# Keeping all of x in SBUF and loading the block-diagonal operand from another queue

**Profile.** The page is one execution under the profiler, slowest core; times in us unless marked ns, Lnnn a source line. Parts: engine busy times, 40 slices in busy tenths (PEclk is TensorE's granted clock), DMA queues, the critical chain, the costliest instruction groups (busy, mean ns, idle before and its releaser), DMA issues.

```text
span 170.2 us, 3203 instructions
## 1 busy us (share of the span) xinstructions
PE 155.8 (92%) x1372; PEld 123.5 (73%) x1372; DVE 66.8 (39%) x125; ACT 56.1 (33%) x93; POOL 13.3 (8%) x19
## 2 busy tenths in 40 slices
PE   6999999999402999999999999999999999999992
PEld 5643445999302999943588888999999998888881
DVE  0919400570007829189999000057585800000000
ACT  3266666665400255610000000075665561000001
POOL 8104000000002020020003000000202000000000
PEclk9999999999955599999999999999999999999999
DMA  4997999699579989668194000001233006819001
GB/s 169 347 362 186 236 274 330 188 344 373 159 245 266 303 265 322 213 131 204 46 353 132 0 4 0 0 0 56 75 90 99 0 4 131 196 42 364 10 0 62
DMA packets 17454, 28.00 MB, mean 165 GB/s; under 512 B 1504, under 2 KB 9952, under 8 KB 16992
## 3 DMA queue, kind: packets, MB, share of 16 engines
q1 hardware_dynamic: 17440, 27.79, 53.7%
HBM read 17.30 MB, written 10.49 MB: 163 GB/s over the span
## 4 chain that ended last, share of the span: by engine, by line
PE 81%; SPq 9%; DMA 6%; issue 2%; ACT 0%; POOL 0%; POOLq 0%
PE acc_ps L651 16%; PE t_ps L616 15%; PE acc_ps L655 8%; PE t_ps L626 7%; PE te_ps L640 6%; PE acc_ps L665 4%; SPq L229 4%; PE t_ps L576 3%; PE t_ps L592 3%; PE acc_ps L552 3%; PE t_ps L559 3%; DMA xb<-x_dims 2%; PE t_ps L597 2%; PE acc_ps L662 2%; PE t_ps L584 2%; SPq L235 2%
## 5 line engine op out<-in xcount | busy, mean ns | idle before, releaser
L616 PE MATMUL t_ps<-xb,z 128*128 128x128 f32 x256 | 34.3, 290 | 9.8 <-issue 9.8
L616 PEld LDWEIGHTS t_ps<-xb,z 128*128 128x128 f32 x256 | 31.6, 200 | 12.9 <-issue 12.5
L488 ACT ACTIVATE t<-t_ps 128x512 f32<-128x512 f32 x32 | 19.1, 597 | 59.8 <-PE t_ps L616 59.8
L405 DVE TENSOR_TENSOR z<-x 128x384 f32<-128x384 f32 x16 | 8.9, 555 | 64.2 <-PE t_ps L628 34.6
L651 PE MATMUL acc_ps<-t,v 128*128 128x256 f32 x128 | 28.2, 381 | 0.0
L651 PEld LDWEIGHTS acc_ps<-t,v 128*128 128x128 f32 x128 | 24.2, 190 | 4.2 <-issue 1.0
L418 DVE TENSOR_TENSOR z<-x 128x1024 f32<-128x1024 f32 x16 | 19.4, 1212 | 0.0
L628 PE MATMUL t_ps<-xb,z 128*64 128x64 f32 x256 | 19.1, 231 | 0.0
L626 PE MATMUL t_ps<-xb,z 128*64 128x64 f32 x256 | 19.1, 231 | 0.0
L626 PEld LDWEIGHTS t_ps<-xb,z 128*64 128x64 f32 x256 | 16.9, 143 | 2.0 <-issue 0.2
L338 POOL COPY xe<-x 128x512 f32<-128x512 f32 x8 | 8.8, 1096 | 116.6 <-DMA xb<-x_dims 116.6
(11 more groups left out here) (71 smaller groups left out, 125.4 us busy)
## 6 DMA issues: line engine op xcount, KB each, us to landing
d_te<-te SPq DMA_DIRECT2D x4, 768.0 KB, 8.1
w_sb<-w SPq DMA_DIRECT2D x8, 256.0 KB, 5.2
x<-x_dims SPq DMA_DIRECT2D x8, 256.0 KB, 4.8
xb<-x_dims SPq DMA_DIRECT2D x32, 64.0 KB, 3.9
v<-d_row SPq DMA_DIRECT2D x1, 2048.0 KB, 8.6
gram<-d_te SPq DMA_DIRECT2D x2, 1024.0 KB, 6.0
d_row<-te SPq DMA_DIRECT2D x4, 256.0 KB, 3.3
d_flip<-te SPq DMA_DIRECT2D x4, 256.0 KB, 3.2
```

Of the source, the lines that this page charges most:

```text
L488: act.activation(t1[:, :, at:at + QUAD_B], t1_ps[quad % 3][:, :].rearrange("p (b h) -> p h b", h=FIELDS), ACT.Copy).then_inc(t1_copied, 1)
L616: last = pe.matmul(t1_ps[quad % 3][:, i * P:(i + 1) * P], z1[r][:, g, :], xb[u % 2][:, :, first + g, :], start=True, stop=True)
```

**Old kernel.**

| | before |
|---|---|
| time, median of 3 (lowest to highest) | 172.66 us (172.46 to 172.91) |
| the profiled execution: time / span | 171.94 / 170.2 us |
| busy: TensorE / VectorE / ScalarE / GpSimd | 155.8 / 66.8 / 56.1 / 13.3 us |
| mean granted TensorE clock | 0.958 |
| chain of waits: TensorE / SyncE's queue / DMA / issue | 81% / 9% / 6% / 2% |
| moved by DMA | 28.00 MB, 165 GB/s over the span |
| TensorE's only long idle time | 9.8 us, before a `t_ps` product of `cubes` (L616) |
| loads of x / of xb | 8 of 256 KB, 4.8 us to landing / 32 of 64 KB, 3.9 us |
| v1 from d_row1 / v2 from d_row2 | 2048 KB, 8.6 us / 1024 KB, 5.7 us |

**Reference program.**

```python
def _L0_rec_ref(inputs, W0, W1):
    b, n, k = inputs.shape
    x = inputs
    res = []
    for W in (W0, W1):                     # W0: (32*32, 128), W1: (32*128, 128)
        prev = x.shape[1]
        z = jnp.einsum('bhd,bmd->bhmd', inputs, x).reshape(b, n * prev, k)
        x = jnp.einsum('bpd,pj->bjd', z, W)
        res.append(x)
    out = jnp.sum(jnp.concatenate(res, axis=1), axis=-1)
    return out                             # (512, 256)
```

**Change tried.** x becomes one tile of all rounds, loaded in four parts of four rounds (512 KB each), two of them at the start and two behind all loads of v. xb has one round per buffer and four buffers, loaded by four DMA issues a round from GpSimd's queue. xe has one round per buffer and is copied by ScalarE, two rounds ahead, in place of GpSimd. The stores of the across products stand ahead of load_rows1; load_flips1 stands ahead of the extra stores and load_extra behind load_flips2. ve and moved_e lie in w_cross, and add_extra comes after the other additions. The zeros for d_flip1 come from out_sb.

```diff
-        x = [sb(f"x{r}", [P, UNIT_GROUPS, FIELDS]) for r in range(2)]
-        xe = [sb(f"xe{r}", [P, UNIT_GROUPS, X_COLS]) for r in range(2)]
-        xb = [sb(f"xb{r}", [P, GROUP_B, UNIT_GROUPS, FIELDS]) for r in range(2)]
+        x = sb("x", [P, OCTS * OCT, FIELDS])
+        xe = [sb(f"xe{r}", [P, OCT, X_COLS]) for r in range(2)]
+        xb = [sb(f"xb{r}", [P, GROUP_B, OCT, FIELDS]) for r in range(RING)]
...
+            def load_x(n):
+                groups = slice(n * PART_OCTS * OCT, (n + 1) * PART_OCTS * OCT)
+                cols = slice(groups.start * FIELDS, groups.stop * FIELDS)
+                sp.dma_start(x[:, groups, :].rearrange("p g f -> p (g f)"), x_dims[:, cols]).then_inc(x_loaded[n], 16)
...
-            load_rows1()
             for half in range(HALVES):
                 store_across(half)
             for half in range(HALVES):
                 store_across_flips(half)
+            load_rows1()
+            load_flips1()
             store_extra()
-            load_extra()
-            load_x(2)
-            load_flips1()
-            load_x(3)
             load_rows2()
             load_flips2()
+            load_extra()
             sp.dma_start(w_rows_sb[:, :, :].rearrange("p k j -> p (k j)"), w0_rows).then_inc(w_rows_loaded, 16)
-            load_x(4)
+            for n in range(2, X_PARTS):
+                load_x(n)
             store_te(0)
-            for u in range(5, UNITS):
-                load_x(u)
...
-            for u in range(UNITS):
-                pool.wait_ge(x_loaded[u % 2], 16 * X_LOADS * (u // 2 + 1))
-                if u >= 2:
-                    pool.wait_ge(te_done, UNIT * (u - 1))
-                pool.tensor_copy(xe[u % 2][:, :, 0:FIELDS], x[u % 2][:, :, :]).then_inc(xe_copied, 1)
+            for o in range(OCTS):
+                r = o % RING
+                cols = slice(o * OCT * FIELDS, (o + 1) * OCT * FIELDS)
+                if o < RING:
+                    pool.wait_ge(xb_cleared, o + 1)
+                else:
+                    pool.wait_ge(te_done, o - RING + 1)
+                for b in range(GROUP_B):
+                    rows = slice(b * DIMS, (b + 1) * DIMS)
+                    pool.dma_start(xb[r][rows, b, :, :].rearrange("p g f -> p (g f)"), x_dims[rows, cols])\
+                        .then_inc(xb_loaded[r], 16)
...
-                if o % UNIT == 0:
-                    dve.wait_ge(x_loaded[u % 2], 16 * X_LOADS * (u // 2 + 1))
+                if o % PART_OCTS == 0:
+                    dve.wait_ge(x_loaded[o // PART_OCTS], 16)
...
             for o in range(2, CHUNK_OCTS + 1):
                 products(o)
-                if o == 4:
-                    add_extra()
             for n in range(NATURAL1 + NATURAL2):
                 add_natural(n)
                 if n > 0:
                     add_flipped(n - 1)
             add_flipped(NATURAL1 + NATURAL2 - 1)
+            add_extra()
...
+            def copy_x(o):
+                if o % PART_OCTS == 0:
+                    act.wait_ge(x_loaded[o // PART_OCTS], 16)
+                if o >= 2:
+                    act.wait_ge(te_done, o - 1)
+                act.activation(xe[o % 2][:, :, 0:FIELDS], x[:, o * OCT:(o + 1) * OCT, :], ACT.Copy).then_inc(xe_copied, 1)
...
             for i in range(STAGED):
                 copy_staged(i)
+                if i in (ACROSS - 1, ACROSS):
+                    copy_x(i - ACROSS + 1)
...
                 copy_t1(o, 1)
                 copy_t2(o)
                 copy_te(o)
+                if o + 2 < OCTS:
+                    copy_x(o + 2)
...
-                if o % UNIT == 0:
-                    pe.wait_ge(x_loaded[u % 2], 16 * X_LOADS * (u // 2 + 1))
+                r, rb = o % 2, o % RING
+                pe.wait_ge(xb_loaded[rb], 16 * GROUP_B * (o // RING + 1))
```

More of the change, by code:

```diff
@@ L18 @@
 OCTS = BATCH // (OCT * GROUP_B)
-UNIT = 2
-UNITS = OCTS // UNIT
-UNIT_GROUPS = UNIT * OCT
+X_PARTS = 4
+PART_OCTS = OCTS // X_PARTS
+RING = 4
 CHUNKS = 2
@@ L43, with quads2_kernel @@
 HJ = FIELDS * J
-def early_kernel(nc, x_dims, w0_turned, w0_rows, w1, out):
+def quads2_kernel(nc, x_dims, w0_turned, w0_rows, w1, out):
     with ExitStack() as ctx:
@@ L65, in early_kernel @@
         v2 = sb("v2", [P, HALF, J])
-        ve = sb("ve", [P, SLOTS_EACH, J])
         flip1 = sb("flip1", [P, FIELDS, J])
         flip2 = sb("flip2", [P, HALF, J])
-        moved_e = sb("moved_e", [P, SLOTS_EACH, J])
         near_stage = t1[:, 0:2 * PIECES, :].rearrange("p (s h) n -> p s (h n)", s=PIECES)
@@ L81, in early_kernel @@
         w_cross = sb("w_cross", [P, FIELDS, FIELDS])
+        ve = w_cross[:, HALF:FIELDS, :].rearrange("p v h -> p (v h)").rearrange("p (k j) -> p k j", j=J)
+        moved_e = w_cross[:, 0:HALF, :].rearrange("p v h -> p (v h)").rearrange("p (k j) -> p k j", j=J)
         w_cross_flip = sb("w_cross_flip", [P, BLOCKS, FIELDS, FOUR])
@@ L107, in early_kernel @@
         w_rows_loaded = sem("w_rows_loaded")
-        x_loaded = [sem(f"x_loaded{r}") for r in range(2)]
+        x_loaded = [sem(f"x_loaded{n}") for n in range(X_PARTS)]
         zeros_made = sem("zeros_made")
@@ L111, in early_kernel @@
         xb_cleared = sem("xb_cleared")
+        xb_loaded = [sem(f"xb_loaded{r}") for r in range(RING)]
         w_cross_made = sem("w_cross_made")
@@ L149, in early_kernel @@
         xe_copied = sem("xe_copied")
-        X_LOADS = 1 + GROUP_B
         Z1_OPS = 3
@@ L159, in _ @@
         def _(sp):
-            def load_x(u):
-                r = u % 2
-                if u >= 2:
[L163 to L172, removed]
+            def load_x(n):
+                groups = slice(n * PART_OCTS * OCT, (n + 1) * PART_OCTS * OCT)
+                cols = slice(groups.start * FIELDS, groups.stop * FIELDS)
+                sp.dma_start(x[:, groups, :].rearrange("p g f -> p (g f)"), x_dims[:, cols]).then_inc(x_loaded[n], 16)
             def load_w1(k):
@@ L184, in clear_flips @@
             def clear_flips():
-                sp.wait_ge(xb_cleared, 1)
-                zeros = xb[0][0:FIELDS, 1:3, :, :].rearrange("p b g f -> p (b g f)").rearrange("p (n j) -> p n j", j=J)
+                sp.wait_ge(zeros_made, 1)
+                zeros = out_sb[0:FIELDS, :, :].rearrange("p k b -> p (k b)").rearrange("p (n j) -> p n j", j=J)
                 for r in (3, 6):
-                    sp.dma_start(near_flips[:, :, r * J:(r + 1) * J], zeros).then_inc(flips_cleared, 16)
+                    for n in range(2):
+                        half = slice(n * 4, (n + 1) * 4)
+                        sp.dma_start(near_flips[:, half, r * J:(r + 1) * J], zeros).then_inc(flips_cleared, 16)
             def store_near_rows():
@@ L239, in load_extra @@
                 sp.wait_ge(near_stored, 16 * NEAR_STORES)
-                sp.dma_start(ve[:, :, :].rearrange("p h j -> p (h j)"),
+                sp.dma_start(ve.rearrange("p h j -> p (h j)"),
                              d_extra.rearrange("e (s k) j -> (e s) (k j)", s=SLOT_GROUPS)).then_inc(ve_loaded, 16)
-                sp.dma_start(moved_e[:, :, :].rearrange("p h j -> p (h j)"),
+                sp.dma_start(moved_e.rearrange("p h j -> p (h j)"),
                              d_square.rearrange("c n (s k) j -> (c n s) (k j)", s=SLOT_GROUPS)).then_inc(ve_loaded, 16)
@@ L253, in load_flips1 @@
                 sp.wait_ge(far_stored, 16 * PIECES)
-                sp.wait_ge(flips_cleared, 16 * 2)
+                sp.wait_ge(flips_cleared, 16 * 4)
                 sp.dma_start(flip1[:, :, :], d_flip1.rearrange("h r j -> r h j")).then_inc(moved1_loaded, 16)
@@ L331, in _ @@
                 pool.memset(w_cross[:, own, own], 0.0).then_inc(w_cross_cleared, 1)
-            for r in range(2):
+            for r in range(RING):
                 pool.memset(xb[r][:, :, :, :], 0.0).then_inc(xb_cleared, 1)
-            for u in range(UNITS):
-                pool.wait_ge(x_loaded[u % 2], 16 * X_LOADS * (u // 2 + 1))
-                if u >= 2:
-                    pool.wait_ge(te_done, UNIT * (u - 1))
-                pool.tensor_copy(xe[u % 2][:, :, 0:FIELDS], x[u % 2][:, :, :]).then_inc(xe_copied, 1)
+            for o in range(OCTS):
[9 more added lines that the diff above has]
+                        .then_inc(xb_loaded[r], 16)
         @block.vector
@@ L393, in products @@
             def products(o):
-                u, r = o // UNIT, o % 2
-                groups = slice((o % UNIT) * OCT, (o % UNIT + 1) * OCT)
-                xs = x[u % 2][:, groups, :].rearrange("p g f -> p (g f)")
-                if o % UNIT == 0:
-                    dve.wait_ge(x_loaded[u % 2], 16 * X_LOADS * (u // 2 + 1))
+                r = o % 2
+                xs = x[:, o * OCT:(o + 1) * OCT, :].rearrange("p g f -> p (g f)")
+                if o % PART_OCTS == 0:
+                    dve.wait_ge(x_loaded[o // PART_OCTS], 16)
                 if o >= 2:
@@ L421, in products @@
                 corners = xs.rearrange("p (g n i) -> p g i n", g=OCT, i=4)[:, :, 0:4:3, :]
```

(26 more changed lines are left out.)

**Predicted.** TensorE was taken as busy except for one hole, which would move to 60 to 69 us, awaiting part 2 of x: 3.7 us won less 2.8 is 1 us, plus any earlier landing, leaning to 171.0 us, range 165.5 to 174.

**After the run.** Run time went up by 1.4%.

| kernel | median (lowest to highest) | ratio to before, 95% interval |
|---|---|---|
| before, beside the changed kernel | 172.56 us (171.76 to 172.91, 4 runs) | |
| changed | 174.62 us (174.12 to 175.97, 4 runs) | 1.0138 (1.0072 to 1.0205) |

The changed kernel is slower by 1.4%. Forecast was 171.0 us, with a range of 165.5 to 174.

What follows compares the result with a forecast made beforehand.

Steps and rivals of the forecast that it cites:

- the old hole: TensorE in the old kernel, 44 to 54 us: 0.43 us of work, third x tile queued behind all stores; with slow round 12.6 us.
- the hole moves: TensorE before the raw-weight products: idle from 60 to 69 us, as ScalarE's copies and VectorE's products(8) need part 2 early.
- the landing of part 2, put at 67 us: SyncE's queue: x for rounds 8 to 11 estimated in SBUF at 67 us, end of ScalarE's copies at 69.
- the old kernel's load with as many bytes ahead of it: Load x(4) in the old kernel: some 18.5 MB before it, landed at 72.9 us; starting point for part 2's landing.
- the forecast's own sum: Raw-weight products' start: 72.7 - 69 = 3.7 us won, less a slow stretch worth 2.8, is 1 us.
- its term for the clock: TensorE after the moved hole: clock falls as before, a slow stretch worth 2.8 us.
- an early landing: Part 2 in SyncE's queue: full queues of long loads make earlier landing possible, each us given back; hence leaning to 171.0 us.
- The 18.5 MB counted ahead of part 2: DMA traffic before part 2's load: some 18.5 MB by the diff, as many bytes as before x(4) in the old kernel.
- the wait for the extra stores, put at 2 us: SyncE's second row load: its new wait for the extra stores gives back some 2 us of up to 5.4 won.
- The named way to the other side: Shared DMA engines: operand loads of rounds 4 to 7 go first, part 2 lands at 70 to 71, 173.8 us; slower 0.27.
- full clock penalty: TensorE after its idle time: the clock falls as before, a slow stretch worth 2.8 us.

**Why the prediction was wrong.**

**Main cause.** The changed kernel took 174.62 us instead of 172.56. The loads of x for rounds 8 to 11 (part 2) were placed behind both row loads, both flip loads, the extra loads and w_rows in SyncE's queue. They landed at 70.9 us. ScalarE's copy of round 8's x waited for them, ahead of its copies of round 7, and VectorE's products of round 8 ahead of the additions. TensorE, done with round 7 at 60.2, stood still until 72.95, where the old kernel began its raw-weight products at 72.74, and then ran the first ten of them 2.2 us longer at the low clock: together 2.4 us, and the span grew by 2.3. With this one load put ahead of the first row load the kernel took 160.65 us, 6.4% less than the old kernel by the ratio, and TensorE went on at 60.81. The rest of the change was a gain of some 12 us, and one load in the wrong place took 14 away.

**Right: the old hole goes.** The old kernel's idle time at 44 to 54 us was forecast to go. TensorE works there without a break, and rounds 0 to 7 end at 60.2 us (60 forecast).

**Right: the hole moves, by two engines, and the clock falls again.** Idle from 60 to 69 was forecast, 60.2 to 72.95 came. With ScalarE's copy moved out of the way alone, the kernel took 170.7 us, and TensorE waited 7.7 us for VectorE instead. The mean granted clock at 61 to 73 was 0.61: it was at 0.50, the lower of TensorE's two levels (1.2 against 2.4 GHz), from 63.6 to 77.3 us. The first ten raw-weight products took 6.66 us instead of 4.49. That is 2.2 us, where 2.8 was forecast from the old kernel's first round after its hole, which took 6.7 us instead of 3.9.

**The step that failed: the landing of part 2, put at 67 us.** The forecast started from 72.9 us, where the old kernel's load with as many bytes ahead of it had landed. Up to 5.4 us of DMA time unused at 44 to 54 and 61 to 73 us could be won back, and the new wait of the second row load for the extra stores would cost 2. That gives 72.9 - 5.4 + 2 = 69.5, not 67. The landing came at 70.9. With 69.5 the forecast's own sum has ScalarE's copies end at 71.5, wins 72.7 - 71.5 = 1.2 us, loses 2.8 to the clock and so comes to 1.6 us lost: 174.3 us, on the right side and 0.3 us from the measured 174.62. So near a hit would have been partly luck: with the real landing of 70.9 the same sum gives 175.7, as its term for the clock was 0.6 us too high. The forecast leaned towards an early landing that its own terms did not give, and that nothing in the old trace spoke for.

**What the sum left out: the operands of rounds 8 to 11.** The 18.5 MB counted ahead of part 2 hold the operand loads of rounds 0 to 7 only. With four buffers GpSimd's queue also brings rounds 8 to 11, 0.5 MB, from 48.7 us on. With those held back until part 2 had landed, TensorE's wait fell by 1.5 us and the median by as much, to 173.39 from 174.93 us on the same chip; the faster five of its twelve runs point to 3.4 us. 1.5 us would cover the 1.4 us from 69.5 to 70.9. The Trainium skill's page "DMA: Bandwidth & Descriptors", section "Issuing engines are not separate DMA queues", says that transfers started by different engines run on the same 16 DMA engines and interleave; this agrees with it, in that 0.5 MB of one queue delayed a load of another by about 1.5 us.

**About right: the wait for the extra stores, put at 2 us.** The DMA time left unused there was 2.6 us; with these stores put ahead of the row loads, part 2 landed 1.6 us earlier and the kernel took 172.71 us.

**The named way to the other side had the right landing, but not the time that follows from it.** It said that the operand loads of rounds 4 to 7 would push part 2 to 70 or 71, "with the full clock penalty", and the time to 173.8. The landing was 70.9. But by the forecast's own terms such a landing costs more: the copies end at 72 to 73, that is 0.7 us won to 0.3 lost, less 2.8 for the clock, 174.8 to 175.8 us. So the upper end of the range, 174, lay below a case that the forecast itself had named. Of the reason, what is shown is the part of the operand loads of rounds 8 to 11, later ones than it named; those of rounds 4 to 7 were not tested.

**Not a cause: the across stores ahead of the first row load.** With the old order of the two the kernel took 175.1 us.

**What to carry to other kernels.**

When a transfer is hoisted out of one wait, follow it to its new place in the queue and compare its landing with the first instruction of every engine that needs it, not only of the engine on the chain: here VectorE (from 54.4 us) and ScalarE (from 56.9) ran ahead into the next stage and blocked on its data while work of this stage was still to be done. Order a queue by deadlines: 0.5 MB needed that early, behind some 7 MB that could wait, cost 14 us. And add up the terms of a landing time before leaning on it: 2.5 us that no term gave turned a forecast loss into a gain. Do the same for the rival that is named, and let the range reach as far as it does.

**What the runs showed of the hardware.**

- A small store can hold SyncE's queue for long behind a backlog of loads. In the changed kernel the first of four 64 KB stores took 14.16 us to issue behind 4 MB of loads, and the other three 0.59 to 0.60 each; issued ahead of those loads, all four took 4.8 us, and then the second row load took 12.0 us to issue instead. In these two kernels the wait fell on whichever issue came next behind the 4 MB.
- GpSimd issues one 32 KB operand load in 0.50 us, 1.96 us for the four of a round. A round takes TensorE 3.9 us, so GpSimd kept up. These loads had a queue of their own and landed in 5.2 us (median; 8.9 at most) while SyncE's 2 MB row load took 13.8. The Trainium skill, "DMA: Bandwidth & Descriptors", section "Queues, rings and completion order", says that each DMA engine takes turns between the queues that have work; the trace agrees in so far as the operand loads passed the backlog. They are not free of it: in the kernel with part 2 ahead, one took 10.8 us and TensorE waited 0.8 us.
- A gap of 12.7 us ahead of the raw-weight products cost 2.2 us more after it at the lower clock; the kernel with part 2 ahead, whose longest gap there was 0.8 us, had a mean granted clock of 1.00 over its span, against 0.96. When the clock rises again matters as much as when TensorE restarts: in the changed kernel and in the one with the extra stores ahead it rose at 77.3 us, TensorE had restarted at 72.95 and 71.31, and the first ten products took 6.66 and 7.48 us.
